# Layer 0's product reads its base rows from SBUF instead of from a PSUM copy that ScalarE makes

## The chip, the core and the metric

The kernel runs on one core of one Trainium2 chip. The metric is the device time of one execution in microseconds. Engines are named as the profile names them: PE is TensorE, PEld its weight loads, DVE is VectorE, ACT is ScalarE, POOL is GpSimd, SP is SyncE, whose work here is to issue DMAs.

## The reference, cut to what matters

A batch of 512 samples picks 32 rows of 16 numbers each from 32 tables. Three cross layers follow, each with a ReLU, and then a small three-layer network:

```python
e = stack([tbl_f[ids[:, f]] for f in range(32)], axis=1)          # (512, 32, 16)
x0 = xk = e
for W in (W0, W1, W2):                                            # hidden sizes 64, 64, 64
    xk = relu(einsum('bmd,bhd,mhk->bkd', x0, xk, W))
    outs.append(sum(xk, axis=2))
z = concatenate(outs, axis=1)
h = concatenate([z, dense_ctx], axis=1)
h = maximum(h @ W_top1 + b_top1, 0)
h = maximum(h @ W_top2 + b_top2, 0)
y = h @ W_top3
```

So each layer multiplies pairs of rows elementwise (`x0` with `xk`) and multiplies the products by a weight matrix. In layer 0 both factors are `x0`.

## The kernel before, in words

The batch is cut into 17 parts. Parts 0 and 1 have 16 samples each (tiles of 256 columns), parts 2 to 16 have 32 samples each (tiles of 512 columns). The 128 partitions hold fields or hidden rows, and the columns hold samples times the embedding width of 16.

For each part, POOL gathers table rows into `x0` by indirect DMAs (L332, 8 for a part of 32 samples), ACT's queue parks them in DRAM (`park`, L277), and SP loads them back twice in other layouts: once as `base` (L294, one tile of 512 columns, every field on four partitions) and once as `wide` (L306, four loads of four tiles, where each tile is the same rows turned by some fields). SP works through the parts in order, in one queue. `base` has two buffers, `wide` three.

The work of a part in one layer is a stage, and a stage is made of products. A product multiplies one tile (`one`, broadcast four times) by four tiles of `wide`, which gives four tiles of `z` (L425 on DVE, L348 on POOL). PE then multiplies these four tiles by weights (L663, 16 matmul records). Layer 0 has one such product and one square (`z_square`, made by ACT). Layers 1 and 2 have four products each, of which POOL takes none to two, as the tables `POOL1` and `POOL2` say. The factor `one` lies in PSUM for DVE in all three layers: `ps_x0` in layer 0, `x1_bank` in layer 1, `ps_x2` in layer 2. POOL reads SBUF copies of the layers' outputs (`x1_copy`, `x2_copy`). ACT makes all of these by ReLU from PE's output banks `ps_y` (L474), with a third copy `both` for the sums that DVE takes (L371).

The order of stages is written out by hand in `STAGES`. In the steady part it runs (1, n), (0, n+1), (2, n-1), (1, n+1) and so on, where the first number is the layer and the second the part. DVE, POOL and PE each work through their own products in this order. Layer 0's product of part p is called L0(p) here. DVE's order around it is: the first layer 1 product of part p-1, the reduction L371, the second and third layer 1 product of part p-1, L0(p), the layer 2 products of part p-2 (four, or three where POOL takes one), the first layer 1 product of part p, and so on. So L0(p) is the third product after a reduction L371. DVE writes `z` in five slots and POOL in two (`z_own`), so an engine that multiplies may run ahead of PE by that much.

ACT copies the base rows of part p to the one bank `ps_x0` (L468) once the base load has landed and L0(p-1) is done, and counts `x0_ready`. Right behind this it squares them from SBUF (L470). Both follow the stage that `BASE_AFTER` names, one part ahead of their use. L0(p) waits on `x0_ready`. SP's base load of part p waits until the copy and the square of part p-2 have been made, because it writes the same buffer. For parts 0 and 1 there is no base load: PE spreads the rows into `ps_x0` (`spread_part`), and DVE reads them there.

Of the kernel before, what the change touches and what calls it, by code (L numbers as in the profile page):

```python
# [8 lines left out]
ACT = mybir.ActivationFunctionType  # L9
# [17 lines left out]
def width(part):  # L27

    return C * SIZES[part] * D
# [19 lines left out]
EARLY = 2  # L49
# [35 lines left out]
BASE_AFTER = {(1, 1): 2, (2, 1): 3, (1, 2): 4} | {(2, n - 1): n + 2 for n in range(3, PARTS - 2)}  # L85
# [34 lines left out]
def vector_done(layer, part):  # L120

    return 1 + max(n for n, x in enumerate(DVE_PRODUCTS) if x[:2] == (layer, part))
# [54 lines left out]
def build(nc, ins, out):  # L177
    rows = nc.dram_tensor("x0_rows", (PARTS, 2 * F * PW), F32, kind="Internal").ap()

    with ExitStack() as ctx:  # L180
        def sb(name, shape, dt=F32):
            return ctx.enter_context(nc.sbuf_tensor(name, shape, dt))

        def ps(name, shape):
            return ctx.enter_context(nc.psum_tensor(name, shape, F32))

        def sem(name):
            return ctx.enter_context(nc.semaphore(name))
# [5 lines left out]
        base = [sb(f"base{s}", [P, PW]) for s in range(2)]  # L194
# [30 lines left out]
        ps_x2 = ps("ps_x2", [P, 2, PW])  # L225
        ps_x0 = ps("ps_x0", [P, PW])
# [13 lines left out]
        base_in = [sem(f"base_in{s}") for s in range(2)]  # L240
# [2 lines left out]
        w12_in = sem("w12_in")  # L243
        top_in = sem("top_in")
        w0_ready = sem("w0_ready")
        x0_ready = sem("x0_ready")
        z_vector = sem("z_vector")
        z_pool = sem("z_pool")
        square_ready = sem("square_ready")
# [20 lines left out]
        def x1_bank(part):  # L270
            return ps_mlp if part in X1_APART else ps_x1
# [12 lines left out]
        @block.sync  # L284
        def _(sp):
            sp.dma_start(ids[:], ins["ids"]).then_inc(ids_in, 16)

            def load_base(part):
                sp.wait_ge(rows_parked[part], 16)
                if part >= EARLY + 2:  # L290
                    sp.wait_ge(x0_ready, part - EARLY - 1)
                    sp.wait_ge(square_ready, part - 1)
                pw = width(part)
                sp.dma_start(base[part % 2][:, 0:pw],  # L294
                             bass.AP(rows.tensor, part * 2 * F * PW, [[pw, F], [0, 4], [1, pw]])
                             ).then_inc(base_in[part % 2], 16)

            def load_wide(part):
                pw = width(part)
                for g in range(part < EARLY, 4):  # L300
                    for former in former_readers(part, g):
                        if on_pool(*former):
                            sp.wait_ge(z_pool, POOL_PRODUCTS.index(former) + 1)
                        else:
                            sp.wait_ge(z_vector, DVE_PRODUCTS.index(former) + 1)
                    sp.dma_start(tiles(part, 4 * g, 4 * g + 4),  # L306
                                 bass.AP(rows.tensor, part * 2 * F * PW + (4 * g + 1) * pw,
                                         [[pw, F], [4 * pw, 4], [1, 4 * pw]])
                                 ).then_inc(wide_in[part % WIDE_SLOTS][g], 16)

            for part in range(EARLY):
                park(sp, part)
                sp.wait_ge(rows_parked[part], 16)
                load_wide(part)
            for part in range(EARLY, PARTS):
                load_base(part)
                load_wide(part)

            sp.wait_ge(hid_ready, HIDS * len(CHUNKS))
            sp.dma_start(out.rearrange("b one -> one b"), y_row).then_inc(out_done, 16)  # L320
            sp.wait_ge(out_done, 16)
# [41 lines left out]
        @block.vector  # L363
        def _(dve):
            dve.wait_ge(w0_in, 32)
            nc.vector.tensor_tensor(w0[:].rearrange("p t k -> p (t k)"), w0[:].rearrange("p t k -> p (t k)"),  # L366
                                    w0_mirror, ALU.add).then_inc(w0_ready, 1)

            def reduce01(part):
                dve.wait_ge(both_ready, both_count(1, part))  # L370
                nc.vector.tensor_reduce(pooled01[:, samples(part, part + 1)],  # L371
                                        both[part % 2][:, 0:width(part)].rearrange("p (s d) -> p s d", d=D),
                                        AX_X, ALU.add).then_inc(reduced01, 1)

            def reduce2(j):
                parts = SUMS3[j]
                dve.wait_ge(x3_ready, 2 * (parts[-1] + 1))
                if len(parts) == 2:
                    if pairs3(parts[0]) > 0:
                        dve.wait_ge(copied2, 2 * pairs3(parts[0]))  # L380
                    pw = width(parts[0])
                    nc.vector.tensor_reduce(sum3[:, 0:pw // D], x3[:, 0:pw].rearrange("p (s d) -> p s d", d=D),
                                            AX_X, ALU.add).then_inc(reduced2, 1)
                else:
                    nc.vector.tensor_reduce(pooled2[0:K, samples(parts[0], parts[0] + 1)],  # L385
                                            x3[0:K, 0:width(parts[0])].rearrange("p (s d) -> p s d", d=D),
                                            AX_X, ALU.add).then_inc(reduced2, 1)

            def set_apart(part):

                if part == 0:
                    dve.wait_ge(picks_in, 16)
                dve.wait_ge(rows_in[part], 16 * SIZES[part])
                run = SIZES[part] * D
                nc.vector.tensor_tensor(  # L395
                    apart[part].rearrange("p (c n) -> p c n", c=C),
                    x0[:, BEGIN[part] * D:BEGIN[part + 1] * D].unsqueeze(1).broadcast_to([P, C, run]),
                    mask.unsqueeze(2).broadcast_to([P, C, run]), ALU.mult).then_inc(apart_ready, 1)

            set_apart(0)  # L400
            for product in PRODUCTS:
                if is_square(*product) or on_pool(*product):
                    continue
                layer, part, g = product
                pw = width(part)
                if product == (1, 0, 0):
                    set_apart(1)
                n = DVE_PRODUCTS.index(product)
                if n >= ZSLOTS:
                    dve.wait_ge(z_used, consumed(DVE_PRODUCTS[n - ZSLOTS]))  # L410
                if g == 0 and layer == 0 and part < EARLY:
                    dve.wait_ge(spread, 3 * (part + 1))
                elif g == 0 and layer == 0:
                    dve.wait_ge(x0_ready, part - EARLY + 1)
                elif g == 0 and layer == 1:
                    dve.wait_ge(x1_ready, 4 * (part + 1))
                elif g == 0:
                    dve.wait_ge(x2_ready, 4 * (part + 1))
                if g == 0 and part < EARLY:
                    dve.wait_ge(spread_copied, 2 * (part + 1))  # L420
                else:
                    dve.wait_ge(wide_in[part % WIDE_SLOTS][g], 16 * loads(part, g))
                one = [ps_x0[:, 0:pw], x1_bank(part)[:, 0:pw], ps_x2[:, part % 2, 0:pw]][layer]
                a, b = GROUPS[layer][g]
                nc.vector.tensor_tensor(z[:, n % ZSLOTS, :, 0:pw], one.unsqueeze(1).broadcast_to([P, 4, pw]),  # L425
                                        by_tile(tiles(part, a, b), part), ALU.mult).then_inc(z_vector, 1)
                if product in SUM01_AFTER:
                    reduce01(SUM01_AFTER[product])
                if sum3_after(product) is not None:
                    reduce2(sum3_after(product))  # L430
            reduce2(len(SUMS3) - 1)

        @block.scalar
        def _(act):
# [26 lines left out]
                nc.scalar.activation(z_square[:, 0:width(part)], ps_x0[:, 0:width(part)],  # L461
                                     ACT.Square).then_inc(square_ready, 1)

            def copy_base(part):
                pw = width(part)
                act.wait_ge(base_in[part % 2], 16 * (part // 2))
                act.wait_ge(z_vector, vector_done(0, part - 1))
                nc.scalar.activation(ps_x0[:, 0:pw], base[part % 2][:, 0:pw], ACT.Copy).then_inc(x0_ready, 1)  # L468
                act.wait_ge(z_used, consumed((0, part - 1, 1)))
                nc.scalar.activation(z_square[:, 0:pw], base[part % 2][:, 0:pw], ACT.Square).then_inc(square_ready, 1)  # L470

# [30 lines left out]
            for n, (layer, part) in enumerate(STAGES):  # L502
# [36 lines left out]
                if (layer, part) in PARK_AFTER:  # L539
                    park(act, PARK_AFTER[layer, part])  # L540
                if (layer, part) in BASE_AFTER:
                    copy_base(BASE_AFTER[layer, part])
                if (layer, part) in MLP_AFTER:
                    mlp(*MLP_AFTER[layer, part])
                if (layer, part) == SMALL_AFTER:
# [195 lines left out]
```

## Time and profile before

| | us |
|---|---|
| time before, median of 3 runs | 329.73 |
| lowest and highest of the 3 runs | 329.39 and 332.99 |
| time of the profiled execution | 327.26 |
| span of the profiled execution | 325.2 |
| busy in the span: PE, DVE, POOL, ACT | 305.5, 280.0, 236.6, 153.4 |

The span runs from the first instruction to the last; the execution's own time is 2.06 us more. The profiled execution was 2.47 us faster than the median of the three runs. Busy time is what an engine spent on instructions other than register, semaphore and DMA-issuing ones.

### The profile page before, as it was taken

The numbers are of one execution on the slowest core, as the hardware profiler recorded it, in microseconds if no ns is written. First come the engines' busy times: TensorE is split into PE (matmuls) and PEld (weight loads), VectorE is DVE, ScalarE is ACT, GpSimd is POOL, SyncE is SP. The second block draws the span as 40 slices with busy tenths as digits, with TensorE's granted clock in tenths as the row PEclk, the third lists the DMA queues.
The fourth block names the chain that finished last, engine by engine and source line by source line (L and its number), as shares of the span: only waits on it lengthen the run. The fifth ranks groups of instructions, "written<-read, shape, count | busy, mean of one in ns | idle before, by whom it ended". The sixth has DMA issues, their size and how long they took to land.

```text
span 325.2 us, 6744 instructions
## 1 busy us (share of the span) xinstructions
PE 305.5 (94%) x2796; PEld 204.1 (63%) x2796; DVE 280.0 (86%) x158; ACT 153.4 (47%) x409; POOL 236.6 (73%) x158
## 2 busy tenths in 40 slices
PE   4999687799898999999999999999999999999996
PEld 2677574465564666566666666666666666666665
DVE  0059998799999999999999999999999997969630
ACT  1134431835282727545473539282746647371403
POOL 4777777588768994799788983899798735959720
PEclk9999999899999999999999999999999999999999
DMA  6445959987649695949577765959393948500000
GB/s 197 126 142 186 391 204 408 401 313 294 267 149 413 181 398 187 393 173 349 195 287 287 292 266 194 377 207 367 91 387 137 378 172 321 230 2 2 0 0 2
DMA packets 22368, 76.15 MB, mean 234 GB/s; under 512 B 4705, under 2 KB 11617, under 8 KB 14530
## 3 DMA queue, kind: packets, MB, share of 16 engines
q1 hardware_dynamic: 12354, 70.20, 55.4%
q10 hardware_dynamic: 5888, 4.47, 4.5%
q0 software_dynamic: 4096, 1.06, 2.6%
q8 instruction: 22, 0.36, 0.4%
q14 instruction: 8, 0.07, 0.1%
HBM read 73.61 MB, written 2.10 MB: 233 GB/s over the span
## 4 chain that ended last, share of the span: by engine, by line
PE 61%; DVE 20%; DMA 7%; issue 7%; POOL 2%; ACT 2%; SPq 1%; DVEq 0%; ACTq 0%
PE ps_y L663 55%; DVE z L425 19%; DMA wide<-x_rows 4%; POOL x L332 2%; DMA x<-in_tables_dram,idx 2%; PE ps_mlp L585 2%; PE ps_mlp L578 1%; DMA ids<-in_ids_dram 1%; PE ps_mlp L580 1%; DVE pooled L371 1%; PE ps_y L683 1%; ACT ps_x L468 1%; SPq L306 1%; DMA x_rows<-x 1%; ACT x L474 0%
## 5 line engine op out<-in xcount | busy, mean ns | idle before, releaser
L425 DVE TENSOR_TENSOR z<-ps_x,wide 128x2048 f32<-128x2048 f32 (+1 forms) x121 | 254.3, 2163 | 15.1 <-issue 6.9
L663 PE MATMUL ps_y<-z,w 128*64 128x256 f32 (+1 forms) x2048 | 221.5, 368 | 12.7 <-DVE z L425 12.2
L663 PEld LDWEIGHTS ps_y<-z,w 128*64 128x64 f32 x2048 | 141.3, 137 | 84.0 <-DVE z L425 13.4
L332 POOL DMA_INDIRECT x<-in_tables_dram,idx x128 | 122.0, 953 | 36.7 <-issue 35.0
L348 POOL TENSOR_TENSOR z_own<-x_copy,wide 128x2048 f32<-128x2048 f32 x25 | 114.0, 4566 | 34.6 <-ACT x_copy L474 23.8
L474 ACT ACTIVATE ps_x<-ps_y 64x256 f32<-64x256 f32 (+1 forms) x128 | 44.4, 347 | 87.1 <-PE ps_y L663 80.8
L663 PE MATMUL ps_y<-z_own,w 128*64 128x256 f32 x400 | 47.1, 379 | 0.0
L663 PEld LDWEIGHTS ps_y<-z_own,w 128*64 128x64 f32 x400 | 28.6, 137 | 14.5 <-issue 0.2
L474 ACT ACTIVATE x_copy<-ps_y 64x256 f32<-64x256 f32 x92 | 34.8, 379 | 2.2
L474 ACT ACTIVATE both<-ps_y 64x256 f32<-64x256 f32 (+1 forms) x68 | 24.9, 366 | 1.7
L474 ACT ACTIVATE x<-ps_y 64x256 f32<-64x256 f32 (+1 forms) x34 | 12.5, 366 | 26.4 <-PE ps_y L663 25.8
L603 PE MATMUL ps_mlp<-w 128*64 128x256 f32 x104 | 13.4, 417 | 4.4 <-DVE w L366 4.4
L603 PEld LDWEIGHTS ps_mlp<-w 128*64 128x64 f32 x104 | 7.9, 151 | 9.0 <-DVE w L366 4.4
L425 DVE TENSOR_TENSOR z<-ps_mlp,wide 128x1024 f32<-128x1024 f32 (+1 forms) x7 | 11.4, 1674 | 2.4 <-issue 2.0
L481 ACT ACTIVATE pooled<-sum 64x32 f32<-64x32 f32 (+1 forms) x14 | 3.2, 227 | 19.5 <-PE ps_y L663 19.3
L371 DVE TENSOR_REDUCE pooled<-both 128x32 f32<-128x512 f32 (+1 forms) x17 | 11.1, 650 | 0.3 <-ACT both L474 0.2
L468 ACT ACTIVATE ps_x<-base 128x512 f32<-128x512 f32 x15 | 9.0, 602 | 3.3 <-DMA base<-x_rows 3.0
L663 PE MATMUL ps_y<-z_square,w 128*64 128x256 f32 (+1 forms) x68 | 9.9, 366 | 0.0
L470 ACT ACTIVATE z_square<-base 128x512 f32<-128x512 f32 x15 | 9.4, 624 | 0.2
L385 DVE TENSOR_REDUCE pooled<-x 64x32 f32<-64x512 f32 x3 | 2.0, 675 | 8.3 <-ACT x L474 8.3
L453 ACT ACTIVATE wide<-ps_x 128x512 f32<-128x512 f32 x4 | 2.4, 598 | 12.8 <-PE ps_x L616 12.8
L395 DVE TENSOR_TENSOR hid<-x 128x256 f32<-128x256 f32 x2 | 0.9, 426 | 8.7 <-DMA x<-in_tables_dram,idx 8.7
(43 smaller groups left out, 78.3 us busy)
## 6 DMA issues: line engine op xcount, KB each, us to landing
wide<-x_rows SPq DMA_DIRECT2D x60, 1024.0 KB, 8.5
base<-x_rows SPq DMA_DIRECT2D x15, 256.0 KB
wide<-x_rows SPq DMA_DIRECT2D x6, 512.0 KB, 5.0
x<-in_tables_dram,idx POOLq DMA_INDIRECT x128, 3.9
x_rows<-x ACTq DMA_DIRECT2D x15, 128.0 KB, 1.8
w<-in_w_dram ACTq DMA_DIRECT2D x1, 1024.0 KB, 6.5
top<-in_W_top_dram ACTq DMA_DIRECT2D x1, 512.0 KB
top1a<-in_W_top_dram ACTq DMA_DIRECT2D x1, 256.0 KB
```

The source lines that it names most:

```text
L306: sp.dma_start(tiles(part, 4 * g, 4 * g + 4), bass.AP(rows.tensor, part * 2 * F * PW + (4 * g + 1) * pw, [[pw, F], [4 * pw, 4], [1, 4 * pw ...
L332: nc.gpsimd.indirect_dma_start(x0[:, n * D:(n + 1) * D], None, ins["tables"], bass.IndirectOffsetOnAxis(ap=idx[:, n:n + 1], axis=0)).then_ ...
L348: nc.gpsimd.tensor_tensor(z_own[:, n % OWN_SLOTS, :, 0:pw], one[:, 0:pw].unsqueeze(1).broadcast_to([P, 4, pw]), by_tile(tiles(part, 4 * g, ...
L371: nc.vector.tensor_reduce(pooled01[:, samples(part, part + 1)], both[part % 2][:, 0:width(part)].rearrange("p (s d) -> p s d", d=D), AX_X, ...
L425: nc.vector.tensor_tensor(z[:, n % ZSLOTS, :, 0:pw], one.unsqueeze(1).broadcast_to([P, 4, pw]), by_tile(tiles(part, a, b), part), ALU.mult ...
L468: nc.scalar.activation(ps_x0[:, 0:pw], base[part % 2][:, 0:pw], ACT.Copy).then_inc(x0_ready, 1)
L470: nc.scalar.activation(z_square[:, 0:pw], base[part % 2][:, 0:pw], ACT.Square).then_inc(square_ready, 1)
L474: nc.scalar.activation(dst[rows, c * half:(c + 1) * half], ps_y[c * K:c * K + K, bank, 0:half], ACT.Relu).then_inc(done, 1)
L578: nc.tensor.matmul(ps_mlp[:, k * SLICE:k * SLICE + count], top1a[:, q], pooled01[:, cols], start=True, stop=False)
L585: mm = nc.tensor.matmul(ps_mlp[:, 0:count], top2[:, t, q], hid1[:, t, 0:count], start=t == 0, stop=t == N1 // P - 1)
L603: nc.tensor.matmul(bank[K * c:K * c + K, 0:256], w0[:, 0], w0[:].rearrange("p t k -> p (t k)")[:, 0:256], start=True, stop=True)
L663: mm = nc.tensor.matmul(ps_y[K * c:K * c + K, bank, 0:half], weights, moving[:, c * half:(c + 1) * half], start=t == 0, stop=t == total - 1)
```

## The change

L0(p) for parts 2 to 16 reads its factor `one` from the SBUF tile `base[part % 2]` and waits for the DMA that writes it. ACT no longer copies that tile to `ps_x0`; it only squares it. The semaphore `x0_ready` goes. SP's base load of part p now waits for L0(p-2), the reader of the same buffer, in place of the copy. Parts 0 and 1 stay as they are. `wide`, the other factor, has always been in SBUF.

```diff
             def load_base(part):
                 sp.wait_ge(rows_parked[part], 16)
                 if part >= EARLY + 2:
-                    sp.wait_ge(x0_ready, part - EARLY - 1)
+                    sp.wait_ge(z_vector, vector_done(0, part - 2))
                     sp.wait_ge(square_ready, part - 1)
...
                 elif g == 0 and layer == 0:
-                    dve.wait_ge(x0_ready, part - EARLY + 1)
+                    dve.wait_ge(base_in[part % 2], 16 * (part // 2))
...
-                one = [ps_x0[:, 0:pw], x1_bank(part)[:, 0:pw], ps_x2[:, part % 2, 0:pw]][layer]
+                x0_wide = ps_x0 if part < EARLY else base[part % 2]
+                one = [x0_wide[:, 0:pw], x1_bank(part)[:, 0:pw], ps_x2[:, part % 2, 0:pw]][layer]
...
-            def copy_base(part):
+            def square_base(part):
                 pw = width(part)
                 act.wait_ge(base_in[part % 2], 16 * (part // 2))
-                act.wait_ge(z_vector, vector_done(0, part - 1))
-                nc.scalar.activation(ps_x0[:, 0:pw], base[part % 2][:, 0:pw], ACT.Copy).then_inc(x0_ready, 1)
                 act.wait_ge(z_used, consumed((0, part - 1, 1)))
                 nc.scalar.activation(z_square[:, 0:pw], base[part % 2][:, 0:pw], ACT.Square).then_inc(square_ready, 1)
```

## Rows read from the trace of the kernel before

**Rows 1.** The page: busy us (share of the span) and instructions of each engine.

```profile
PE 305.5 (94%) x2796; PEld 204.1 (63%) x2796; DVE 280.0 (86%) x158; ACT 153.4 (47%) x409; POOL 236.6 (73%) x158
```

**Rows 2.** Waits from 80 to 300 us: waiter, releaser, total us, times, longest.

```profile
PEld ps_y L663 <- DVE z L425: 8.5, 13, 1.2
```

**Rows 3.** Groups by shape: output and input, count, busy us, mean ns, idle before.

```profile
L425 DVE TENSOR_TENSOR z<-ps_x,wide 128x2048 f32<-128x2048 f32 x107 | 238.0, 2287 | 8.9 <-issue 6.9 <-DMA wide<-x_rows 2.0
L332 POOL DMA_INDIRECT x<-in_tables_dram,idx x128 | 122.0, 953 | 36.7 <-issue 35.0 <-ACT x_copy L474 0.9 <-POOL idx L326 0.3
L348 POOL TENSOR_TENSOR z_own<-x_copy,wide 128x2048 f32<-128x2048 f32 x25 | 114.0, 4566 | 34.6 <-ACT x_copy L474 23.8 <-PE ps_y L663 7.0 <-DMA wide<-x_rows 3.6
...
L425 DVE TENSOR_TENSOR z<-ps_x,wide 128x1024 f32<-128x1024 f32 x14 | 16.4, 1218 | 6.2 <-ACT wide L453 6.2
...
L468 ACT ACTIVATE ps_x<-base 128x512 f32<-128x512 f32 x15 | 9.0, 602 | 3.3 <-DMA base<-x_rows 3.0
```

**Rows 4.** Timeline of DVE and POOL, first 38 us: start us, us, engine, line.

```profile
3.90 0.49 DVE L366 TENSOR_TENSOR w<-w,z 128x320 f32<-128x320 f32 x1 [3.90 <-DMA z<-in_w_mirror_dram]
4.06 1.31 POOL L332 DMA_INDIRECT x<-in_tables_dram,idx  x1 [0.28 <-POOL idx L326]
...
10.53 0.43 DVE L395 TENSOR_TENSOR hid<-x 128x256 f32<-128x256 f32 x1 [6.14 <-DMA x<-in_tables_dram,idx]
10.67 1.10 POOL L332 DMA_INDIRECT x<-in_tables_dram,idx  x1 [0.30 <-issue]
...
19.57 0.94 POOL L332 DMA_INDIRECT x<-in_tables_dram,idx  x1 [0.30 <-issue]
20.03 0.42 DVE L395 TENSOR_TENSOR hid<-x 128x256 f32<-128x256 f32 x1 [2.61 <-DMA x<-in_tables_dram,idx]
...
37.76 3.42 DVE L425 TENSOR_TENSOR z<-ps_x,wide 128x2048 f32<-128x2048 f32 x2 [0.71 <-DMA wide<-x_rows]
```

**Rows 5.** Timeline of DVE, the stretches that hold L0(4), (7), (9), (11), (13), (15), (16).

```profile
66.74 2.28 DVE L425 TENSOR_TENSOR z<-ps_x,wide 128x2048 f32<-128x2048 f32 x1
...
115.58 17.67 DVE L425 TENSOR_TENSOR z<-ps_x,wide 128x2048 f32<-128x2048 f32 x8
...
150.32 17.68 DVE L425 TENSOR_TENSOR z<-ps_x,wide 128x2048 f32<-128x2048 f32 x8
...
185.06 15.48 DVE L425 TENSOR_TENSOR z<-ps_x,wide 128x2048 f32<-128x2048 f32 x7
...
220.07 17.66 DVE L425 TENSOR_TENSOR z<-ps_x,wide 128x2048 f32<-128x2048 f32 x8
...
255.22 13.27 DVE L425 TENSOR_TENSOR z<-ps_x,wide 128x2048 f32<-128x2048 f32 x6
...
273.37 6.68 DVE L425 TENSOR_TENSOR z<-ps_x,wide 128x2048 f32<-128x2048 f32 x3
```

**Rows 6.** Timeline of POOL: its products near those layer 0 products, and one gather.

```profile
62.86 4.55 POOL L348 TENSOR_TENSOR z_own<-x_copy,wide 128x2048 f32<-128x2048 f32 x1 [3.64 <-DMA wide<-x_rows]
...
103.56 0.94 POOL L332 DMA_INDIRECT x<-in_tables_dram,idx  x1 [0.30 <-issue]
...
113.98 4.58 POOL L348 TENSOR_TENSOR z_own<-x_copy,wide 128x2048 f32<-128x2048 f32 x1
...
149.36 4.56 POOL L348 TENSOR_TENSOR z_own<-x_copy,wide 128x2048 f32<-128x2048 f32 x1
...
184.46 4.56 POOL L348 TENSOR_TENSOR z_own<-x_copy,wide 128x2048 f32<-128x2048 f32 x1
...
220.08 4.59 POOL L348 TENSOR_TENSOR z_own<-x_copy,wide 128x2048 f32<-128x2048 f32 x1
...
254.11 9.09 POOL L348 TENSOR_TENSOR z_own<-x_copy,wide 128x2048 f32<-128x2048 f32 x2 [2.99 <-ACT x_copy L474]
272.25 9.10 POOL L348 TENSOR_TENSOR z_own<-x_copy,wide 128x2048 f32<-128x2048 f32 x2 [9.06 <-ACT x_copy L474]
```

**Rows 7.** Timeline of PE: the first two layer 2 products after L0(16).

```profile
284.80 3.62 PE L663 MATMUL ps_y<-z,w 128*64 128x256 f32 x32
```

More of the change, by code:

```diff
@@ L245, in build @@
         w0_ready = sem("w0_ready")
-        x0_ready = sem("x0_ready")
         z_vector = sem("z_vector")
@@ L541, in _ @@
                 if (layer, part) in BASE_AFTER:
-                    copy_base(BASE_AFTER[layer, part])
+                    square_base(BASE_AFTER[layer, part])
                 if (layer, part) in MLP_AFTER:
```

## The prediction

> **What bounds the kernel now.** Start with the busy shares [rows 1]: PE 94%, DVE 86%, POOL 73%, ACT 47%. These are averages over the start, the steady part and the end, so look next at who waits in the steady part. DVE's timeline there consists of unbroken rows: eight products of 17.67 us from 115.58 us on, then a reduction, then more products without a gap [rows 5]. And PE's weight loads wait for DVE's `z` 13 times between 80 and 300 us, 8.5 us in all [rows 2]. So the two engines are matched: DVE never rests, and PE runs out of DVE's products about once in each part. A delay of DVE that lasts longer than the few microseconds by which PE lags behind is paid in full. After part 14 this changes: DVE's row at 255.22 us ends at 268.49, and up to the row at 273.37 [rows 5] lie 4.88 us, in which there is one product (2.2 us from start to start) and one reduction (0.6 us). So DVE is idle there for 2.1 us, and a delay of this size disappears. DVE's products cost 2.29 us for 2048 columns, POOL's 4.57 us, a gather of POOL 0.95 us, and ACT's copy of the base 0.60 us [rows 3].
>
> **The copies that go.** ACT makes 15 of them at 0.602 us, 9.0 us in all [rows 3]. None lies on the path: ACT is busy for 47% of the span [rows 1], the copy follows the last ReLU of a stage and is made a part ahead of L0(p), and in the idle column of DVE's products there is no wait for it, only 6.9 us of "issue" and 2.0 us for wide loads [rows 3]. Gain on the path: 0. If ACT were late with ReLUs because of the copies, at most 0.6 us for each part would come back, 9.0 us in all; its idle share speaks against that.
>
> **The new waits.** L0(p) waits for the base DMA directly. SP issues a base load ahead of the same part's wide loads, in one queue, and at the start of the kernel, where loads are latest, L0(2) is released by a wide load, not by the base (at 37.76 us [rows 4]). So the base is there first: 0. SP's base load of part p now waits for L0(p-2). In the same queue, ahead of it, are the wide loads of part p-1, and these wait for layer 2's products of part p-4, which DVE makes right behind L0(p-2). So the new wait is always met when SP comes to it, and nothing queued behind it (the wide loads of part p) starts later: 0. For parts 4 and 5, where the order differs, L0(2) ends at 40.1 us [rows 4] and SP is still busy with part 3; up to 1 us there, and I take 0.
>
> **The product itself.** Does DVE multiply faster or slower with both inputs in SBUF? Its two shapes with a PSUM input give 2287 - 1218 = 1069 ns for 1024 columns, so 1.044 ns a column and 149 ns fixed [rows 3]. The only products with two SBUF inputs take 0.49 us for 320 columns and 0.42 to 0.43 us for 256 [rows 4]: less 334 and 267 ns at the same rate, they leave 156 and 153 to 163 ns. The fixed part is the same within 0.01 us: 15 products, 0 to +0.2 us. I take 0.
>
> The Trainium skill (VectorE: DVE Perf Modes, the section on the TRN2 errata) gives the fixed part as 58 cycles from SBUF and 120 from PSUM, and says itself that this under-predicts. By that rule 15 products would gain about 15 x 65 ns = 1 us. The rows above show no such difference.
>
> **What the second SBUF input can do beside POOL.** This is the cost I believe in. DVE has had such instructions only three times, and POOL was gathering each time. The gather that starts at 10.67 us starts 0.14 us into DVE's two-input product (10.53 to 10.96) and takes 1.10 us, where a gather takes 0.95 [rows 3, 4]. The one at 4.06 us starts under the product of 3.90 to 4.39 and takes 1.31 us; it is also the first of all. The gather already running when the third product starts (19.57 and 20.03) takes 0.94. So a gather that starts under a two-SBUF-input product is longer by 0.16 and 0.36 us, where 0.29 and 0.33 us of the product were left: it looks like a hold that ends about when the product ends. One such row is clean, so this is thin evidence, but nothing else in the trace lengthens a gather.
>
> *POOL held by DVE.* A gather starts every 1.25 us (at 103.56 us: 0.94 and 0.30 idle [rows 6]). Under an L0 of 2.29 us one starts at once or up to 1.25 us late, so it is held for 1.04 to 2.29 us; I take 1.7 us per part. It moves the POOL products that follow by as much, until POOL next waits for `x1_copy` (23.8 us of such waits in all [rows 3]), which resets it.
>
> *DVE held by POOL.* A POOL product reads two SBUF inputs for 4.57 us. If L0(p) becomes due under it, the bounds are 0 (they share, or DVE goes first) and all that is left of POOL's product. I take the whole rest, because the gather's row is nearest and looks like a hold to the end. Each row of [rows 5] but the first begins with the second layer 1 product, and L0 is the third product in it. From start to start a product takes (17.67 - 2.29) / 7 = 2.20 us, so L0 starts 4.40 us behind the start of its row. Part by part, with the POOL products of [rows 6]:
> Part 4: L0 at 66.74, POOL until 67.41: 0.7 us.
> Part 7: L0 at 119.98, POOL until 118.56, moved by 1.7: 0.3 us.
> Part 9: 154.72 against 153.92 + 1.7: 0.9 us.
> Part 11: 189.46 against 189.02 + 1.7: 1.3 us.
> Part 13: 224.47 against 224.67 + 1.7: 1.9 us.
> Part 15: 259.62, and POOL's pair from 254.11 changes over at about 258.65. Moved by 1.7, its first product ends at 260.4: 0.8 us. DVE then idles 2.1 us less, so 0 is paid.
> Part 16: L0 at 277.77, and the second of POOL's pair ends at 281.35: 3.6 us. PE starts the second of the two layer 2 products that follow at 284.80 + 1.81 = 286.6 [rows 7]. DVE has made them 4.40 + 0.6 + 2.2 us after L0's start, at 285.0. So 1.5 us are spare, and 2.1 are paid.
> The other even parts, 5 and parts 2 and 3: no POOL product is near, 0.
> Sum: 0.7 + 0.3 + 0.9 + 1.3 + 1.9 + 0 + 2.1 = 7.2 us. With the longest shift of 2.29 us the parts 7 to 13 give 0.9 + 1.5 + 1.8 + 2.5 = 6.7 in place of 4.4. If POOL's second product wins at part 15 too, DVE is held there for 5.3 us and some 3 us are paid. The upper end of the hold is thus 7.2 + 2.3 + 3 = 12.5 us; the lower end is 0. If a running gather also held DVE, each of the 13 parts with gathers could lose up to 0.95 us, on average a third of that: 4 us. The row at 20.03 speaks against it: that product takes its usual 0.42 us, though it started inside a gather.
>
> The Trainium skill (SBUF — State Buffer, "Who interferes with whom") says that a DVE instruction with two SBUF inputs contends with a POOL instruction that reads SBUF, and that the one that issues second waits for the whole of the other. That is the same mechanism as the hold read from the gather's row; an existing PSUM copy avoids it, so the rule speaks against this change.
>
> On the profiled execution's own time the sum is 327.26 + 7.2 = 334.5 us. That execution was 2.5 us under the median, so on the median it is 329.73 + 7.2 = 336.9 us, rounded to 337.
>
> **The rivals.** *No hold, or a shared one.* If both engines take turns in small pieces, only overlapped time costs: 0.7 us at part 4, 0.2 at 13, and at 15 and 16 mostly slack. Then the time is 329.7 to 331, say 330. For it: the evidence is a single 0.16 us. Against it: that 0.16 us has no other source. *A harder hold.* DVE loses to POOL's second product at part 15, or gathers hold DVE as well: 329.7 + 12.5 to 16, say 343. It is decided by which engine goes first when both wait. *Faster.* ACT's ReLUs come earlier for lack of the 0.6 us copy, and PE and DVE, which wait for ReLUs at each change of layer, gain up to 0.2 us a part: 3 us, 326.7. Against it: ACT waits for PE, not PE for ACT. That the change doesn't do what it says can be left out: the copy is gone and nothing takes its place. POOL's products could also come too late for PE by their shift of 1.7 us; two slots in `z_own` let POOL be a product ahead, so I price this at 0 to 1 us inside the hold's range.
>
> **How the numbers follow.** A measurement of this kernel can tell about 1% (3.3 us) from no change. Hold as summed (333 to 341): 0.57. No hold or shared (328.5 to 332): 0.28. Harder hold (341 to 346): 0.10. Faster: 0.05. The range reaches from the second case to most of the third: 329 to 344. Slower by over 1%: 0.57 + 0.10 = 0.67, within 1%: 0.28 and a part of the faster case, 0.29 in all, faster by over 1%: 0.04.
>
> **What would show it.** In the profile after: L0 is a group of its own shape (z<-base,wide), 15 times, with a mean of 2.29 us if DVE's wait shows as idle time before it, or longer if it shows inside. DVE has gaps or long products at parts 4, 7 to 13 (odd) and 16, ending when a POOL product ends. Gathers under L0 take 2 to 3 us in place of 0.95, some 13 of them, so POOL's gather group grows by some 20 us. ACT loses 9.0 us. PE's waits for DVE grow by about the time lost. The prediction is wrong if L0 keeps 2.29 us and no gap before it while POOL's product runs, or if POOL's groups keep their means.

## The result, and the profile after

The median is 335.64 us (334.23 to 336.50, 4 runs) against 329.56 us before (329.15 to 332.99, 4 runs). The ratio is 1.0175 with a 95% interval of 1.0131 to 1.0219: 6.1 us slower, where 7.2 were forecast. The profiled execution took 335.47 us, 8.2 us more than the one before; its span is 333.3 us. Ratios are taken from runs in the faster of the two states in which the chip executes a kernel and medians from all runs, so a ratio can differ by some tenths of a per cent from that of the medians beside it.

The first view of the kernel after is its list of groups by shape (count, busy us, mean ns, then the idle time before them).

```profile
core 0 of [0], span 333.3 us
L425 DVE TENSOR_TENSOR z<-ps_x,wide 128x2048 f32<-128x2048 f32 x92 | 205.0, 2280 | 3.3 <-issue 3.3
L331 POOL DMA_INDIRECT x<-in_tables_dram,idx x128 | 143.0, 1117 | 36.8 <-issue 35.6 <-ACT x_copy L472 0.6 <-POOL idx L325 0.3
L347 POOL TENSOR_TENSOR z_own<-x_copy,wide 128x2048 f32<-128x2048 f32 x25 | 114.3, 4579 | 21.4 <-ACT x_copy L472 11.0 <-PE ps_y L661 8.6 <-DMA wide<-x_rows 1.6
L425 DVE TENSOR_TENSOR z<-base,wide 128x2048 f32<-128x2048 f32 x15 | 44.6, 2972 | 2.4 <-DMA wide<-x_rows 2.4
```

The 15 layer 0 products are now a group of their own, and they last 2972 ns instead of about 2285: 15 x 0.687 = 10.3 us more of DVE. Their siblings with a PSUM factor keep 2280 ns. The gathers went from 953 ns [rows 3] to 1117: 128 x 0.164 = 21.0 us more of POOL. Nearly all of it lies in 13 gathers that take 2.15 to 2.89 us, each started under one of these products or right behind a POOL product for which one of them had waited (176.54 below). POOL's waits for `x_copy` shrank from 23.8 us [rows 3] to 11.0, because POOL now arrives later. PE's weight loads waited for DVE 13 times and 8.5 us between 80 and 300 us [rows 2]; now:

```profile
PEld ps_y L661 <- DVE z L425: 15.3, 21, 1.2
```

The mean of 2972 hides that 8 of the 15 products are untouched (2.28 to 2.29 us). These are DVE's and POOL's timelines around six of them, L0(7), (10), (11), (13), (15) and (16) (start us, us). The rows answer to [rows 5] and [rows 6].

```profile
117.73 4.58 POOL L347 TENSOR_TENSOR z_own<-x_copy,wide 128x2048 f32<-128x2048 f32 x1
121.70 2.76 DVE L425 TENSOR_TENSOR z<-base,wide 128x2048 f32<-128x2048 f32 x1
...
175.61 2.93 DVE L425 TENSOR_TENSOR z<-base,wide 128x2048 f32<-128x2048 f32 x1
176.54 2.85 POOL L331 DMA_INDIRECT x<-in_tables_dram,idx  x1 [0.16 <-issue]
...
191.37 4.54 POOL L347 TENSOR_TENSOR z_own<-x_copy,wide 128x2048 f32<-128x2048 f32 x1
192.84 5.24 DVE L425 TENSOR_TENSOR z<-base,wide 128x2048 f32<-128x2048 f32 x1
...
230.54 2.28 DVE L425 TENSOR_TENSOR z<-base,wide 128x2048 f32<-128x2048 f32 x1
...
260.21 9.05 POOL L347 TENSOR_TENSOR z_own<-x_copy,wide 128x2048 f32<-128x2048 f32 x2 [1.29 <-ACT x_copy L472]
265.71 5.70 DVE L425 TENSOR_TENSOR z<-base,wide 128x2048 f32<-128x2048 f32 x1
...
278.35 9.08 POOL L347 TENSOR_TENSOR z_own<-x_copy,wide 128x2048 f32<-128x2048 f32 x2 [9.10 <-ACT x_copy L472]
285.11 4.48 DVE L425 TENSOR_TENSOR z<-base,wide 128x2048 f32<-128x2048 f32 x1
```

Read a DVE row with the POOL row above it. POOL's product ends at 122.31, 195.91, 269.26 and 287.43 us; DVE's ends at 124.46, 198.08, 271.41 and 289.59. Each time that is 2.15 to 2.17 us later, whatever the start: the row of DVE begins, and nearly all of its 2.29 us of work is done only when POOL has ended. The time shows inside the instruction, not as idle before it. Where no POOL product is under way (230.54) the product takes 2.28 us. By this reading the seven held products have 0.14 (part 4), 0.47 (7), 0.49 (9), 0.65 (10), 2.95 (11), 3.41 (15) and 2.19 us (16) too much, 10.3 us together; that is the whole surplus of the group.

**A better ruler than the whole time.** The start of the kernel scatters. L0(3) starts at 52.81 us before and 54.36 after, and in the other traces below at 52.9 to 57.0, whatever the kernel. So beside the median this text uses the *tail*: the span less the start of L0(3).

```profile
52.81 4.49 DVE L425 TENSOR_TENSOR z<-ps_x,wide 128x2048 f32<-128x2048 f32 x2 [1.32 <-DMA wide<-x_rows]
```

```profile
54.36 2.29 DVE L425 TENSOR_TENSOR z<-base,wide 128x2048 f32<-128x2048 f32 x1 [1.49 <-DMA wide<-x_rows]
```

The first row is from before, the second from after. The tails are 325.2 - 52.8 = 272.4 and 333.3 - 54.4 = 278.9 us: the change costs 6.6 us in the tail (the figures with two decimals are 272.38 and 278.99), and the remaining 1.5 us of the 8.1 between the spans are scatter of the start.

TensorE's clock does not make this difference. The kernel before has one stretch at the lower of the two clock levels (1.2 GHz) in its tail (mean granted clock 0.59 from 64 to 66 us), the kernel after has none. The kernel with only its gathers moved, the last one below, has none at that point either, and its tail is still 272.4 us, that of the kernel before.

### The profile page after: what moved, and what is told of

Same layout as the page of the kernel before. It is cut to its first block and busy times, and to the rows that moved or that the text cites. A ratio compares the mean times of both kernels' runs of the same rounds, so it can differ in the third digit from the quotient of the medians.

```text
span 333.3 us, 6729 instructions
## 1 busy us (share of the span) xinstructions
PE 308.3 (92%) x2796; PEld 203.2 (61%) x2796; DVE 290.3 (87%) x158; ACT 144.9 (43%) x394; POOL 257.9 (77%) x158
## 5 line engine op out<-in xcount | busy, mean ns | idle before, releaser
L425 DVE TENSOR_TENSOR z<-ps_x,wide 128x2048 f32<-128x2048 f32 (+1 forms) x106 | 221.4, 2139 | 13.1 <-ACT wide L453 7.5
L331 POOL DMA_INDIRECT x<-in_tables_dram,idx x128 | 143.0, 1117 | 36.8 <-issue 35.6
L425 DVE TENSOR_TENSOR z<-base,wide 128x2048 f32<-128x2048 f32 x15 | 44.6, 2972 | 2.4 <-DMA wide<-x_rows 2.4
L601 PE MATMUL ps_mlp<-w 128*64 128x256 f32 x104 | 14.6, 444 | 4.4 <-DVE w L365 4.4
L583 PEld LDWEIGHTS ps_mlp<-hid,top 128*128 128x128 f32 x48 | 5.8, 191 | 2.3 <-issue 2.3
## 6 DMA issues: line engine op xcount, KB each, us to landing
top<-in_W_top_dram ACTq DMA_DIRECT2D x1, 512.0 KB, 10.3
```

What stands on the lines that cost most here:

```text
L331: nc.gpsimd.indirect_dma_start(x0[:, n * D:(n + 1) * D], None, ins["tables"], bass.IndirectOffsetOnAxis(ap=idx[:, n:n + 1], axis=0)).then_ ...
L583: mm = nc.tensor.matmul(ps_mlp[:, 0:count], top2[:, t, q], hid1[:, t, 0:count], start=t == 0, stop=t == N1 // P - 1)
L601: nc.tensor.matmul(bank[K * c:K * c + K, 0:256], w0[:, 0], w0[:].rearrange("p t k -> p (t k)")[:, 0:256], start=True, stop=True)
```

## The experiments

Each kernel ran beside the kernel before on the same chip; "before" in brackets is the latter's median there.

### The operand alone

The kernel before, with ACT's copy, its semaphore and all waits; DVE reads the other tile, and SP also waits for L0(p-2), as in the change, because DVE now reads the buffer that SP overwrites:

```diff
                     sp.wait_ge(x0_ready, part - EARLY - 1)
+                    sp.wait_ge(z_vector, vector_done(0, part - 2))
...
-                one = [ps_x0[:, 0:pw], x1_bank(part)[:, 0:pw], ps_x2[:, part % 2, 0:pw]][layer]
+                x0_wide = base[part % 2] if part >= EARLY else ps_x0
+                one = [x0_wide[:, 0:pw], x1_bank(part)[:, 0:pw], ps_x2[:, part % 2, 0:pw]][layer]
```

> ScalarE still copies every base to the PSUM bank and VectorE still waits for that copy; only the operand of layer 0's product is read from SBUF. Theory A (VectorE's product with two SBUF inputs and GpSimd's SBUF reads hold each other): the whole loss stays, 334 to 337 us, and the products that become due under a GpSimd product end 2.15 us behind its end. Rival B (the loss comes from the copy's removal, the new waits on VectorE and SyncE or ScalarE's other timing): back to 329 to 331 us.

Measured: 335.09 us (before: 331.13), ratio 1.0158 (1.0034 to 1.0282); tail 278.8 us. The holds are those of the changed kernel to 0.05 us, except that part 4 has none. L0(11) as an example:

```profile
191.60 4.54 POOL L349 TENSOR_TENSOR z_own<-x_copy,wide 128x2048 f32<-128x2048 f32 x1
193.03 5.26 DVE L427 TENSOR_TENSOR z<-base,wide 128x2048 f32<-128x2048 f32 x1
```

So the loss does not come from the 9.0 us of copies that ACT no longer makes, nor from DVE's changed wait: the tail with them is 278.8, without them 279.0. What is left is the operand and SP's new wait, which this kernel has too. The kernels below in which POOL only gathers show that this wait costs nothing.

### Seven products back to PSUM, and the reverse

The condition becomes `part not in (4, 7, 9, 10, 11, 15, 16)` among those that read SBUF, and in a second kernel `part in (...)` alone.

> As the kernel with only the operand changed, but the layer 0 products of parts 4, 7, 9, 10, 11, 15 and 16, the seven that were held after the change, read the PSUM copy. Theory A: 329.6 to 331.5 us; gathers are still lengthened in the other parts, and part 13 can become held by up to 1.9 us, because GpSimd is late there. Rival C (every product from SBUF costs something, held or not; or the loss comes from the gathers): 8 of 15 parts keep it, so 332.5 us or more.

Measured: 331.89 us (before: 331.13), ratio 1.003 (0.9973 to 1.0087); tail 274.1 us, 1.8 more than before. The median is 0.4 us over what Theory A expected, and its interval, 330.2 to 334.0 us, takes in Rival C's 332.5 as well; the trace tells them apart. Part 13 is held:

```profile
225.91 4.57 POOL L349 TENSOR_TENSOR z_own<-x_copy,wide 128x2048 f32<-128x2048 f32 x1
228.64 4.01 DVE L427 TENSOR_TENSOR z<-base,wide 128x2048 f32<-128x2048 f32 x1
```

That is 1.72 us, and part 14 has 0.64. The other six products that read SBUF take 2.28 to 2.30 us, so reading SBUF costs nothing in itself, and the two holds are enough for the 1.8 us of the tail.

> The reverse: only the layer 0 products of parts 4, 7, 9, 10, 11, 15 and 16 read SBUF. Theory A with its second half (GpSimd's product is under VectorE's because the gathers under the product before were held): the gathers of parts 6 and 8 are not held, so parts 7 and 9 are not held any more, while 4, 11, 15 and 16 are: 332.5 to 334.5 us. If gathers play no role, all seven are held as before: 335 to 336.5 us. Rival B: 329 to 331 us.

Measured: 334.72 us (before: 331.13), ratio 1.0175 (1.0044 to 1.0306), so 1.5 to 10 us and no help in choosing between 333 and 336. The trace decides: the tail is 275.4 us, 3.1 over before, and only parts 11 (0.49), 15 (3.42) and 16 (2.17) are held. Part 4, expected to be held, is free, as in the kernel with the operand alone. Parts 7, 9 and 10 are free although they read SBUF exactly as in the changed kernel. These are the rows for part 7:

```profile
117.30 4.58 POOL L349 TENSOR_TENSOR z_own<-x_copy,wide 128x2048 f32<-128x2048 f32 x1
...
124.01 2.29 DVE L427 TENSOR_TENSOR z<-base,wide 128x2048 f32<-128x2048 f32 x1 [0.62 <-DMA wide<-x_rows]
```

POOL's product ends at 121.88 us, 2.1 us ahead of L0(7), and 1.5 us ahead if DVE's wait of 0.62 us is left out. What differs is what lies ahead of them: L0(6) and L0(8) read PSUM here, the gathers under them are not lengthened (POOL's gathers have 7.3 us too much instead of 21.0), and POOL is out of the way in time. The two directions of the hold thus work together.

### Two SBUF inputs elsewhere

Layer 0 is untouched; in each of 14 parts one of DVE's layer 1 products reads ACT's SBUF copy, and two waits guard that copy.

```diff
+                if (layer, g) == (1, 1) and POOL1[part] > 0:
+                    dve.wait_ge(x1_copied, 4 * copies(POOL1, part))
+                    one = x1_copy[:, 0:pw]
...
                     if POOL1[part] > 0:
+                        act.wait_ge(z_vector, vector_done(1, part - 1))
```

> The kernel before, with layer 0 untouched. VectorE's second product of layer 1 reads its factor from the SBUF copy that ScalarE makes for GpSimd anyway, in the 14 parts that have one; it is due while GpSimd works on the fourth. Theory A: each is held for what is left of GpSimd's product, 2.5 to 3.6 us, 14 x 2.8 = 39 us, less 1 to 2 us of slack in about half the parts: 350 to 368 us. Rival D (something about the base tile, which DMA writes, and not about two SBUF inputs): 329 to 331 us.

Measured: 368.10 us (before: 331.13), ratio 1.120 (1.104 to 1.136); tail 309.3 us.

```profile
L428 DVE TENSOR_TENSOR z<-x_copy,wide 128x2048 f32<-128x2048 f32 x14 | 68.4, 4884 | 0.0
```

14 x (4884 - 2280) = 36.5 us, and the tail grew by 36.9. No idle time lies ahead of these products (0.0 in the row), so the added wait of DVE is not what costs. This tile is written by ACT, not by DMA, and the price is that of the same hold at a worse place: 13 of the 14 products are held, by 1.6 to 4.0 us, and nothing of it is absorbed. The median lies at the upper end of the expected range.

### GpSimd only gathers

`POOL1` and `POOL2` are all zeros, in the kernel before and in the one after.

> The kernel before, with all 25 products of GpSimd given to VectorE. 25 x 2.2 = 55 us more for VectorE, which is the bound: 370 to 385 us. It is the measure for the next kernel.

> The kernel after the change, with all 25 products of GpSimd given to VectorE, so that GpSimd only gathers. Theory A: nothing can hold VectorE; gathers under layer 0's product are lengthened by 1 to 2.2 us each, off the path; the time is that of the same kernel before the change, within 1 us. Rival B or C (waits, ScalarE, or a dearer product from SBUF): 3 to 6 us slower than that.

Measured: 371.91 us (370.33 to 372.01) without the change, 373.01 us (371.81 to 373.55) with it. The medians differ by 1.1 us, a little more than expected, but in the traces L0(3) starts at 55.06 and 56.30 us, and the tails are equal: 315.0 and 315.0 us. The two groups of the second kernel that matter:

```profile
L331 POOL DMA_INDIRECT x<-in_tables_dram,idx x128 | 133.7, 1045 | 39.0 <-issue 38.7 <-POOL idx L325 0.3
...
L425 DVE TENSOR_TENSOR z<-base,wide 128x2048 f32<-128x2048 f32 x15 | 34.2, 2280 | 3.7 <-DMA wide<-x_rows 3.7
```

The gathers are longer by 12.6 us in all than in its partner (121.1 us), and nobody pays for it. DVE's product keeps 2280 ns: no gather held DVE. The second kernel has the change's new waits, SP's included, and no ACT copy, so none of these costs anything in the tail.

### The pairs by themselves

The whole computation is left out here. VectorE and GpSimd run one instruction each (four and three in the last pair), one started a ScalarE copy after the other.

> The whole computation is left out; VectorE and GpSimd run single instructions of this kernel's shapes against each other, one of them started one ScalarE copy (0.6 us) after the other. Theory A: (1) VectorE's product takes 2.28 us alone from PSUM or SBUF; (2) started 0.6 us into GpSimd's product of 4.57 us it takes 2.28 us from PSUM, and from SBUF about 4.57 - 0.6 + 2.15 = 6.1 us; with 512 columns in place of 2048 about 4.5 us; (3) GpSimd's product started under VectorE's takes 4.57 us beside PSUM, and about 1.6 us more beside SBUF; (4) a gather started under VectorE's takes 0.95 beside PSUM and about 2.5 beside SBUF; (5) VectorE's product started inside a gather takes 2.28 us. Open: whether GpSimd's one-input copy and its memset, which only writes, hold VectorE (theory A says the copy does and the memset does not), and how four and three products in a row take turns. Rival (fine sharing): in (2) and (3) both take longer by less than half of their overlap.

The timeline of this kernel (start us, us). `small` and `small_p` are in SBUF, `bank` is in PSUM; rows of a pair stand together.

```profile
14.14 2.29 DVE L99 TENSOR_TENSOR out_v<-small,wide_v 128x2048 f32<-128x2048 f32 x1 [14.14 <-ACT act_out L88]
...
17.13 2.29 DVE L99 TENSOR_TENSOR out_v<-bank,wide_v 128x2048 f32<-128x2048 f32 x1 [0.69 <-ACT act_out L88]
...
29.06 4.50 POOL L114 TENSOR_TENSOR out_p<-small_p,wide_p 128x2048 f32<-128x2048 f32 x1 [2.17 <-ACT act_out L88]
29.52 2.29 DVE L99 TENSOR_TENSOR out_v<-bank,wide_v 128x2048 f32<-128x2048 f32 x1 [10.10 <-ACT act_out L89]
...
34.34 4.50 POOL L114 TENSOR_TENSOR out_p<-small_p,wide_p 128x2048 f32<-128x2048 f32 x1 [0.79 <-ACT act_out L88]
34.82 6.17 DVE L99 TENSOR_TENSOR out_v<-small,wide_v 128x2048 f32<-128x2048 f32 x1 [3.01 <-ACT act_out L89]
...
42.20 4.57 DVE L99 TENSOR_TENSOR out_v<-small,wide_v 128x512 f32<-128x512 f32 x1 [1.22 <-ACT act_out L89]
...
53.28 2.29 DVE L99 TENSOR_TENSOR out_v<-small,wide_v 128x2048 f32<-128x2048 f32 x1 [3.52 <-ACT act_out L88]
53.84 6.08 POOL L114 TENSOR_TENSOR out_p<-small_p,wide_p 128x2048 f32<-128x2048 f32 x1 [1.31 <-ACT act_out L89]
...
64.51 2.29 DVE L99 TENSOR_TENSOR out_v<-small,wide_v 128x2048 f32<-128x2048 f32 x1 [1.55 <-ACT act_out L88]
65.26 2.36 POOL L122 DMA_INDIRECT rows<-in_tables_dram,idx  x1 [2.86 <-ACT act_out L89]
69.98 0.95 POOL L122 DMA_INDIRECT rows<-in_tables_dram,idx  x1 [2.36 <-ACT act_out L88]
70.26 2.29 DVE L99 TENSOR_TENSOR out_v<-small,wide_v 128x2048 f32<-128x2048 f32 x1 [3.46 <-ACT act_out L89]
...
73.28 1.89 POOL L118 COPY out_p<-wide_p 128x2048 f32<-128x2048 f32 x1 [2.36 <-ACT act_out L88]
73.77 3.55 DVE L99 TENSOR_TENSOR out_v<-small,wide_v 128x2048 f32<-128x2048 f32 x1 [1.22 <-ACT act_out L89]
...
78.04 1.80 POOL L120 MEMSET out_p<- 128x2048 f32 x1 [2.87 <-ACT act_out L88]
78.53 2.29 DVE L99 TENSOR_TENSOR out_v<-small,wide_v 128x2048 f32<-128x2048 f32 x1 [1.21 <-ACT act_out L89]
...
81.56 17.50 POOL L114 TENSOR_TENSOR out_p<-small_p,wide_p 128x2048 f32<-128x2048 f32 x3 [1.72 <-ACT act_out L88]
82.04 21.38 DVE L99 TENSOR_TENSOR out_v<-small,wide_v 128x2048 f32<-128x2048 f32 x4 [1.21 <-ACT act_out L89]
```

Alone, the product takes 2.29 us from either memory. Started under POOL's it takes the same 2.29 us with its factor in PSUM, and with the factor in SBUF it takes 6.17 us and ends 2.15 us behind it; with a quarter of the columns it still takes 4.57. The other way round POOL takes 6.08 instead of 4.50. A gather that starts under DVE's product takes 2.36 us; one that is already running takes 0.95 us and does not disturb DVE. POOL's copy, with one input, holds DVE (its end plus 2.15 us), its memset does not. The last pair shows how they share: four DVE and three POOL products take 21.9 us together, nearly the sum of their times, 4 x 2.29 + 3 x 4.50 = 22.7. POOL's second and third last 6.54 us each, so one of DVE's ran ahead of each of them: the engines alternate. With the factor in PSUM, the four took 8.88 us beside POOL's 13.45.

### GpSimd steps aside

The changed kernel; two of GpSimd's products wait for VectorE's layer 0 product, and then, in a second kernel, some gathers move as well.

```diff
+YIELD = {(2, 13, 3): 15, (2, 14, 2): 16}
...
+                if (layer, part, g) in YIELD:
+                    pool.wait_ge(z_vector, vector_done(0, YIELD[layer, part, g]))
...
-GATHERS = [..., (5, 5), (4, 3), (3, 4), (4, 3), (5, 5), (4, 3), (4, 3), (4, 3), (5, 5), (4, 0)]
+GATHERS = [..., (6, 5), (4, 2), (5, 4), (4, 2), (5, 4), (4, 2), (6, 3), (4, 2), (5, 5), (4, 0)]
```

> The kernel after the change, and GpSimd's products (2, 13, 3) and (2, 14, 2) wait until VectorE has finished layer 0's product of part 15 and 16. TensorE needs them some 7 to 9 us after their ends, so the waits cost nothing. Theory A: these two holds (3.4 and 2.2 us in the trace after the change) vanish. Up to the start of part 15 the changed kernel had lost 4.55 us and at the end 6.6, so 2.1 us come back: 333 to 334 us where the changed kernel has 335.6. If the order of the two engines does not matter: 335 to 336 us.

Measured: 335.12 us (before: 329.95), ratio 1.0178 (1.0150 to 1.0207). By the median nothing came back, where 2 us were expected. In the trace the holds of parts 15 and 16 are gone, and the tail is 276.7 us, 2.3 less than after the change.

```profile
265.51 2.28 DVE L429 TENSOR_TENSOR z<-base,wide 128x2048 f32<-128x2048 f32 x1
267.70 6.68 DVE L429 TENSOR_TENSOR z<-ps_x,wide 128x2048 f32<-128x2048 f32 x3
268.02 4.56 POOL L351 TENSOR_TENSOR z_own<-x_copy,wide 128x2048 f32<-128x2048 f32 x1 [3.46 <-DVE z L429]
```

The changed kernel and this one were run again, side by side:

> The kernel after the change once more, unaltered, on one chip with the next one. The times of one kernel scatter by 1 to 2 us here, as much as what is asked: so far the changed kernel had 335.6 us and the one with GpSimd's two waits 335.1, on different occasions, where the traces (from layer 0's product of part 3 to the end) say 279.0 and 276.7. Expected: 335 to 337 us.

> The changed kernel with GpSimd's two waits, unaltered, beside the run before. If the stretch in the trace tells the cost, 2 to 2.5 us less than it; if the holds at parts 15 and 16 were free for some reason, the same time within 0.7 us.

Measured: 334.74 us (333.78 to 337.33) for the changed kernel and 335.68 us (334.50 to 336.90) with the waits, against 329.60 before. Both medians missed what was expected, the first by 0.3 us, the second by some 3 us. The tails repeated to 0.2 us: 278.8 (279.0 the first time) and 276.8 (276.7). The starts did not: L0(3) started at 56.40 and 56.81 us here, at 54.36 and 54.35 the first time. So the waits take 2.0 to 2.3 us out of the stretch that the trace can show, in both pairs; that they make the whole kernel faster was not shown, since the start scatters by as much.

> The same two waits, and five gathers are moved to earlier or later turns of GpSimd's list, so that its products that end near layer 0's products of parts 7, 9, 11 and 13 start 1.25 us earlier or more. All reads from SBUF stay, and so do the lengthened gathers. Theory A with its second half (GpSimd comes late by the held gathers, and that makes it hold VectorE): nearly all holds vanish: 329.5 to 331 us, the time before the change. If the gathers' delay is not what makes the holds: 332.5 us or more.

Measured: 330.54 us (before: 329.95), ratio 1.0025 (0.9998 to 1.0052); tail 274.1 us. All reads from SBUF remain, the gathers are as long as in the changed kernel (142.6 us in all), and by the tail some three quarters of the loss is gone (1.7 us of 6.6 remain). Parts 7, 9, 11 and 13 are still held by 0.47 to 0.50 us and part 14 by 0.65. For part 7, one of the moved gathers came to lie ahead of POOL's product of part 5 and delayed it by what was saved behind it.

> The kernel before the change with only the moved gathers of the kernel with both remedies. No product has two SBUF inputs, TensorE never waited for GpSimd: no change, 329 to 331 us. It is the measure for whether the remedy alone is worth something.

Measured: 330.55 us (before: 329.95), ratio 1.0040 (1.0008 to 1.0072); tail 272.4 us, that of the kernel before. The moved gathers alone are worth nothing. No version in this text is faster than the kernel before.

## Why the prediction was right, and where its working was not

**The copies and the waits** held. Their terms of 0 were right: the tail is 278.8 us with the copies and DVE's old wait, 279.0 without. SP's new wait held it once, 1.7 us at part 5, where up to 1 us had been left open. SP then waited 18.5 us more for the parked rows of that part, so nothing came of it.

**The product itself** held: 2.29 us from SBUF and from PSUM, alone, and 2280 (SBUF) against 2277 ns (PSUM) in the kernel where POOL only gathers. The shorter fixed part for SBUF that the Trainium skill's page VectorE: DVE Perf Modes states (TRN2 errata) is not seen here.

**The hold** held in both directions, and the choice of "the whole rest" between its ends was right to 0.14 us: a held product ends 2.15 us behind POOL's, where it takes 2.29 us by itself. The rival of a shared hold is out, and the harder hold's question, which engine goes first when both wait, is answered by the alternation above: POOL's second product does not go ahead of a waiting product of DVE. The rule of the Trainium skill (SBUF — State Buffer, "Who interferes with whom") agrees with the runs for the two engines' products, its exception too: POOL's memset, which only writes, left DVE at 2.29 us. A running gather holds nothing, as the row at 20.03 us had said [rows 4].

**The shift of the gathers** was sized well: 21.0 us in all, against "some 20".

**The sum** was 7.2 us; the tail says 6.6 and the medians 6.1. But the part-by-part working gave a near sum from wrong terms, so that the sums agree to 0.6 us is in part luck. Holds, forecast against measured (what was paid for them comes further below):

| part | 4 | 7 | 9 | 10 | 11 | 13 | 15 | 16 |
|---|---|---|---|---|---|---|---|---|
| forecast us | 0.7 | 0.3 | 0.9 | 0 | 1.3 | 1.9 | 0.8 | 3.6 |
| measured us | 0.14 | 0.47 | 0.49 | 0.65 | 2.95 | 0 | 3.41 | 2.19 |

- Part 4: POOL's product ends 0.27 us behind the start of L0(4), where the row of before had 0.67. These starts hang on loads of `wide` (the last wait before this POOL product is one, 3.64 us before and 1.57 after), and in the repeated runs L0(4) is free.
- Parts 10, 11 and 13: the step that failed is "until POOL next waits for `x1_copy`" (...) "which resets it", taken as if it happened in each pair of parts. This is POOL's product ahead of L0(10), before and after:

```profile
166.79 4.57 POOL L348 TENSOR_TENSOR z_own<-x_copy,wide 128x2048 f32<-128x2048 f32 x1 [0.47 <-ACT x_copy L474]
```

```profile
171.81 4.57 POOL L347 TENSOR_TENSOR z_own<-x_copy,wide 128x2048 f32<-128x2048 f32 x1
```

  Counted from L0(3) it is 3.5 us later, while L0(10) is 1.2 us later. POOL waited 0.47 us ahead of it before and no longer waits after, so there was next to nothing to absorb the lengthened gathers. So it holds L0(10), which had been free, and then L0(11) for 2.95 us. DVE's own delay of these 4.5 us then brings L0(13) behind POOL's product, where I had it held. Each hold moves the next meeting; each part was worked out as if the ones ahead had not happened.
- Part 15: the step "Moved by 1.7, its first product ends at 260.4" is wrong. POOL had waited 2.99 us for `x_copy` ahead of that pair [rows 6], so the gathers' delay ends there. L0(15) is due 0.95 us into the pair's second product, as before the change (259.62 against about 258.65), and is held for nearly all of it.
- Part 16: the forecast had 3.6 us of hold. The second of POOL's pair ends 2.32 us behind the start of L0(16), because DVE, held at part 15, comes later.
- What is paid: from L0(3) to L0(13) the kernel before took 171.7 us [rows 5], the one after 176.2. The five holds of parts 4 to 11 sum to 4.7 us, so almost nothing of them was absorbed, as forecast. From there to the end 2.1 more are lost, out of 5.6 of holds: DVE's idle time after part 14 takes up the rest. The forecast had 2.1 for these two parts, though as 0 and 2.1 where the starts of L0(16) and the end show 1.3 and 0.8.

## What to carry to other kernels

Before an operand of a VectorE instruction moves from PSUM to SBUF, look at what GpSimd does at that time: in these runs a second SBUF input made VectorE's product and GpSimd's products, which read SBUF, exclude each other for whole instructions. The instruction by itself costs the same, so the cost lies in the meetings. An idle engine's copy into PSUM can be worth keeping for that alone. Work out such meetings in order of time, carrying each delay on to the next, and note each wait that resets one of the two engines; and where the time scatters at the start, measure from a fixed instruction to the end of the span.

## What the runs showed of the hardware

- A hold shows inside the waiting instruction's duration, not as idle time: VectorE's 512 columns took 4.57 us.
- GpSimd's gathers, too, are held: 2.36 us instead of 0.95, and 2.85 where the gather started behind GpSimd's own product while VectorE had been waiting for it.
- With products waiting on both engines they alternate: seven products in 21.9 us, where one after the other they would take 22.7.
- After L0(3) the schedule repeats between executions to 0.2 us, while its start lay between 52.8 and 57.0 us.
